# Moving a batch's prefixes, places and list scatters into the following turn, and taking the first unit table from one batch less

## What was changed

In the loop, a batch closed in turn t has its `prefixes` and `places` in turn t+1: on TensorE behind the second `seg`, on VectorE behind `y(0)`. Its scatters go in two halves, behind the first gate and behind `norm2`. `KNOWN` is 5 instead of 6. In the last turn (`LAST_SSD`, turn 17) GpSimd gathers the first two units ahead of its gates; the transposes, the copy to SBUF and the weight copies of unit 0 stand within that turn; the unit table stands at the end of turn 16.

```diff
-KNOWN = 6
+KNOWN = 5
+def listed_turn(t):
+    g = t - 5 if t <= LAST_SSD else t - 4
+    return (batch(g), g) if 0 <= g < NG else (None, None)
...
 # SyncE: turn 17's store behind the first two id loads
+            sp.wait_ge(s_mm, (XT + ZT) * NG)
             turn(0, 0, 0, body)
+            store(LAST_SSD, *groups(LAST_SSD))
             store(NG + 2, *groups(NG + 2))
...
 # GpSimd, list_tokens
-                def list_tokens():
+                def list_tokens(part=None):
...
-                    for j in range(GS * (g5 + 1 - first)):
+                    for j in range(n) if part is None else range(part * n // 2, (part + 1) * n // 2):
...
 # GpSimd, turn 17
+                    for p in range(2):
+                        pool.wait_ge(s_st[p], CREDIT + 16 * (KNOWN - p))
+                    pool.wait_ge(s_mm, (XT + ZT) * NG)
+                    for v in range(2):
+                        gather_unit(0, 0, v, 0)
                     gate_y(0)
                     gate_y(1)
                     rms()
-                    for p in range(2):
-                        pool.wait_ge(s_st[p], CREDIT + 16 * (KNOWN - p))
-                    gather_unit(0, 0, 0, 0)
                     gate_y(2)
                     gate_y(3)
                     norm2()
-                    gather_unit(0, 0, 1, 0)
+                    list_tokens()
                     return
 # GpSimd, other turns
                 gate_y(0)
+                list_tokens(0)
                 rms()
                 gate_y(1)
                 if t + 2 < NG:
                     gather(t + 2)
                 gate_y(2)
                 norm2()
+                list_tokens(1)
                 gate_y(3)
-                list_tokens()
                 if t + 1 < NG:
                     norm1(t + 1)
...
 # ScalarE, end of turn 17 (and no longer behind the loop)
                     copy_side()
+                    copy_x(0)
...
 # TensorE, turn 17
                     seg(1)
+                    prefixes()
                     cbx(1)
...
                     side_back()
+                    transpose_x(0, 0)
                     out_product(0)
 # TensorE, other turns
                 project(1)
                 seg(1)
+                prefixes()
                 y(0)
...
                 y(3)
-                prefixes()
 # TensorE, behind the loop
-            pe.wait_ge(s_sdc, NG + 1)
-            transpose_x(0, 0)
...
 # VectorE, turn 17
-                    early_units()
                     weights(0)
                     weights(1)
+                    places()
                     y(0)
...
                     weights(3)
+                    dve.wait_ge(s_wc, n_w)
+                    dve.wait_ge(s_early, 1)
+                    unit_weights(0, 0, 0, 0)
                     residual(0)
 # VectorE, other turns
                 y(0)
+                places()
...
                     clip(t + 1)
-                places()
+                if t + 1 == LAST_SSD:
+                    early_units()
 # VectorE, behind the loop
-            unit_weights(0, 0, 0, 0)
             unit_weights(0, 0, 1, 1)
```

More of the change, by code:

```diff
@@ L73 @@
 ROWS = 32
-STEPS = dict(norm=3, quant=2, clip=3, tap=10, soft=9, ssd=4, h1=2, pick1=1, pick2=8, find=6)
+STEPS = dict(norm=3, quant=2, clip=3, tap=10, soft=9, ssd=4, h1=2, pick1=1, pick2=6, place=2, find=6)
 def wait(eng, sem, value):
@@ L136, in groups, with pipeline @@
     return (t - k if 0 <= t - k < NG else None for k in range(5))
-def pipeline(body):
-    for t in range(LAST_SSD + 1):
+def pipeline(body, turns=LAST_SSD + 1):
+    for t in range(turns):
         body(t, *groups(t))
@@ L444, in body @@
                     sp.dma_start(hr_by_seq[:, GS * g5:GS * (g5 + 1), :], hr[:, g5 % 2, :, :]).then_inc(s_st[g5 % 2], 16)
-            pipeline(body)
+            pipeline(body, LAST_SSD)
             experts_sp(sp, body)
@@ L526, in norm2 @@
                     nc.gpsimd.tensor_tensor(shift2[:, :], minus2[:, :], rstd2[:, :], ALU.mult).then_inc(s_nr2, 1)
-                def list_tokens():
-                    if batch(g5) is None:
+                def list_tokens(part=None):
+                    of, g = listed_turn(t)
+                    if of is None:
                         return
-                    b, first = batch(g5)
-                    p = b % 2
-                    if g5 == 0:
+                    b, first = of
+                    n, p = GS * (g + 1 - first), b % 2
+                    if g == 0:
                         pool.wait_ge(s_fill, 80)
                     pool.wait_ge(s_dest, CREDIT + b + 1)
-                    for j in range(GS * (g5 + 1 - first)):
+                    for j in range(n) if part is None else range(part * n // 2, (part + 1) * n // 2):
                         nc.gpsimd.indirect_dma_start(
@@ L875, in body, with copy_x @@
                 sum_rows()
+            def copy_x(unit):
+                act.wait_ge(f_t, unit + 1)
+                nc.scalar.copy(fx_a[:, :], tp[:, 0:TL])
+                for n in range(2):
+                    last = nc.scalar.copy(fx_b[n * DB:(n + 1) * DB, :], tp[0:DB, TL:2 * TL])
+                last.then_inc(f_x, 1)
             rounded(0)
@@ L883, in _ @@
             before = [0]
[L885 to L891, removed]
             def gelus(m, i, v, unit):
@@ L913, in _ @@
             act.wait_ge(s_wc, n_w)
-            copy_x(0)
             normed2, squares, from_tp, copy_side, exp_logits = body(NG + 2, *groups(NG + 2))
@@ L958, in _, with transpose_x @@
             pe.wait_ge(s_prep, 1)
+            def transpose_x(v, turn_):
+                pe.wait_ge(f_g[v], 16 * UT * (turn_ + 1))
+                for t in range(UT):
+                    nc.tensor.transpose(tp[:, t * P:(t + 1) * P], xg[:, v, t, D:D + P], ident[:, :])
+                    last = nc.tensor.transpose(tp[0:DB, TL + t * P:TL + (t + 1) * P], xg[:, v, t, D + P:2 * D], ident[:, :])
+                last.then_inc(f_t, 1)
             def body(t, g1, g2, g3, g4, g5):
@@ L1100, in prefixes @@
                 def prefixes():
-                    if batch(g5) is None:
+                    of, g = listed_turn(t)
+                    if of is None:
                         return
-                    b, first = batch(g5)
-                    n = GS * (g5 + 1 - first)
+                    b, first = of
+                    n = GS * (g + 1 - first)
                     pe.wait_ge(s_oh, CREDIT + b + 1)
                     wait(pe, s_dest, CREDIT + b)
-                    wait(pe, s_h1, 2 * cap(t - 2))
+                    wait(pe, s_h1, 2 * cap(t - 3 if t <= LAST_SSD else t - 2))
                     if b == BATCHES - 1:
@@ L1525, in pick @@
                     v.tensor_copy(ohu[:, at, :], oh[:, 0:n5, 1, :])
+                    link.end()
                 def places():
-                    if b5 is None:
+                    of, g = listed_turn(t)
+                    if of is None:
                         return
-                    p, link = b5 % 2, chains["pick2"]
-                    dve.wait_ge(s_pf, b5 + 1)
-                    link(tt(dst[:, 0:n5, :], misc[:, PFC:PFC + n5 * NE].rearrange("p (j e) -> p j e", j=n5), oh[:, 0:n5, 0, :],
+                    b, first = of
+                    n, p, link = GS * (g + 1 - first), b % 2, Chain(dve, ch["place"], b, STEPS["place"])
+                    dve.wait_ge(s_pf, b + 1)
+                    link(tt(dst[:, 0:n, :], misc[:, PFC:PFC + n * NE].rearrange("p (j e) -> p j e", j=n), oh[:, 0:n, 0, :],
                             ALU.mult))
-                    link(v.tensor_reduce(dest[:, 0:n5], dst[:, 0:n5, :], AX.X, ALU.add))
+                    link(v.tensor_reduce(dest[:, 0:n], dst[:, 0:n, :], AX.X, ALU.add))
                     link.end()
-                    wait(dve, s_sc[p], listed(p, b5))
-                    dve.wait_ge(s_oh, CREDIT + b5 + 1)
+                    wait(dve, s_sc[p], listed(p, b))
+                    dve.wait_ge(s_oh, CREDIT + b + 1)
                     tt(acc[:, :], acc[:, :], more[:, :], ALU.add)
-                    if b5 == KNOWN:
+                    if b == KNOWN:
                         tt(early[:, 0, :], misc[0:1, PFC:PFC + NE], base_e[:, :], ALU.subtract)
-                    if b5 == BATCHES - 1:
-                        tt(lst[:, 0, :], misc[0:1, PFC + n5 * NE:PFC + (n5 + 1) * NE], base_e[:, :], ALU.subtract)
-                    v.tensor_copy(desti[:, p, 0:n5], dest[:, 0:n5]).then_inc(s_dest, 1)
+                    if b == BATCHES - 1:
+                        tt(lst[:, 0, :], misc[0:1, PFC + n * NE:PFC + (n + 1) * NE], base_e[:, :], ALU.subtract)
+                    v.tensor_copy(desti[:, p, 0:n], dest[:, 0:n]).then_inc(s_dest, 1)
                 if t > LAST_SSD:
@@ L1805, in _ @@
             pipeline(body)
-            dve.wait_ge(s_wc, n_w)
-            dve.wait_ge(s_early, 1)
-            unit_weights(0, 0, 0, 0)
             unit_weights(0, 0, 1, 1)
```

## The program it belongs to

```python
h = tok_ref(x, weight)                              # rounded embedding rows
h = h + attn_ref(layernorm(h), ...)                 # projection, conv, SSD, gate, RMS, out projection
h = h + ffn_ref(layernorm(h), ...)
# ffn_ref
route_c = argmax(softmax(h @ Wsc + bsc)); route_u = argmax(softmax(h @ Wsu + bsu))
dropped = rank of the token in its expert, by confidence, >= N / 4
out = expert_mix(h, route_c, W1c, ...) + dropped * expert_mix(h, route_u, W1u, ...)
```

## Baseline

| | before |
|---|---|
| time, median of 3 | 1068.1 us (1067.28 to 1074.15) |
| the profiled execution | 1069.56 us, span 1067.8 us, mean granted clock 0.962 |
| PE busy | 922.9 us (86%) |
| DVE busy | 678.0 us (63%) |
| ACT busy | 583.9 us (55%) |
| POOL busy | 531.8 us (50%) |
| list scatters (`list_c<-tok,desti`) | x64, 65.7 us busy on POOL, 1027 ns each |
| chain that ended last | PE 39%, DVE 25%, ACT 13%, issue 12%, POOL 8% |

### One profiled run, no edit

One profiled execution on the slowest core, in us unless ns is written; L12 is line 12 of the kernel. 1 busy time (PEld: TensorE's weight loads), 2 busy tenths in 40 slices (PEclk: granted clock), 3 DMA queues, 4 the chain that ended last, 5 costly groups with the idle time before them and its releaser, 6 DMA issues.

```text
span 1067.8 us, 19889 instructions
## 1 busy us (share of the span) xinstructions
PE 922.9 (86%) x5743; PEld 600.0 (56%) x5744; DVE 678.0 (63%) x1999; ACT 583.9 (55%) x1196; POOL 531.8 (50%) x638
## 2 busy tenths in 40 slices
PE   0678899888988988899989788899988999999985
PEld 0233455455544554555455556677776676767774
DVE  3678999898898988989879614566671221212120
ACT  3657887787768877887685344323332323233330
POOL 6322436356354373561523517443437777775452
PEclk9899999999899999999898789999998999999997
DMA  4910011011101110110000122123431212222220
GB/s 111 319 51 9 16 46 44 4 47 46 46 3 45 46 48 1 47 46 31 3 31 31 49 62 80 49 80 116 139 88 45 70 49 66 56 62 74 69 58 22
DMA packets 50001, 61.54 MB, mean 58 GB/s; under 512 B 22524, under 2 KB 41688, under 8 KB 49412
## 3 DMA queue, kind: packets, MB, share of 16 engines
q0 software_dynamic: 16704, 30.54, 9.9%
q1 hardware_dynamic: 28580, 24.93, 7.7%
q10 hardware_dynamic: 4640, 5.13, 1.6%
HBM read 36.24 MB, written 25.92 MB: 58 GB/s over the span
## 4 chain that ended last, share of the span: by engine, by line
PE 39%; DVE 25%; ACT 13%; issue 12%; POOL 8%; DMA 2%; DVEq 0%; ACTq 0%; POOLq 0%
DVE xbc L1432 9%; PE cx L1217 6%; PE yb L1217 5%; PE mm L1205 4%; PE mm L1201 4%; PE mm L1055 4%; PE mm L1059 3%; PE sg L1201 3%; POOL list_c L537 3%; POOL list_u L573 2%; DVE mix L1452 2%; ACT rows_s L745 2%; DMA xg<-hr_dram,ids 2%; ACT h L692 2%; PE sg L973 2%
## 5 line engine op out<-in xcount | busy, mean ns | idle before, releaser
L1432 DVE SCALAR_TENSOR_TENSOR xbc<-mm,cw,xbc 128x508 f32<-128x508 f32 (+2 forms) x231 | 168.5, 740 | 32.0 <-ACT xbc L720 26.5
L1055 PE MATMUL mm<-xt_a,win_a 128*128 128x512 f32 x248 | 142.7, 658 | 36.5 <-DVE xbc L1432 27.1
L901 ACT ACTIVATE ht<-mm,b1s 128x256 f32<-128x256 f32 x102 | 44.7, 472 | 222.3 <-PE sg L1205 219.7
L512 POOL TENSOR_TENSOR ybuf<-ybuf,zs 128x384 f32<-128x384 f32 x64 | 68.7, 1073 | 108.7 <-DVE ybuf L1465 108.5
L589 POOL DMA_INDIRECT xg<-hr_dram,ids x80 | 81.1, 1013 | 80.5 <-DVE res L1759 44.8
L608 POOL DMA_INDIRECT out_dram<-osb,ids_s x80 | 82.3, 1028 | 64.2 <-DVE osb L1769 44.9
L720 ACT ACTIVATE xbc<-mm,cb,cw 128x512 f32<-128x512 f32 x77 | 56.6, 775 | 102.2 <-PE mm L1059 102.2
L1769 DVE TENSOR_TENSOR osb<-cx,res 128x192 f32<-128x192 f32 x40 | 14.2, 356 | 128.4 <-PE cx L1217 119.1
L1201 PE MATMUL mm<-fx_a,w1a_t 128*128 128x256 f32 x240 | 81.7, 423 | 13.7 <-issue 7.6
L1205 PE MATMUL mm<-fx_b,w1b_t 64*128 64x256 f32 x240 | 85.2, 436 | 0.0
L1205 PE MATMUL sg<-fx_b,w1b_t 64*128 64x256 f32 x240 | 85.2, 436 | 0.0
(11 more groups left out here) (275 smaller groups left out, 2051.2 us busy)
## 6 DMA issues: line engine op xcount, KB each, us to landing
hr_dram<-hr SPq DMA_DIRECT2D x16, 768.0 KB, 3.5
w2s<-in_w2c_dram SPq DMA_DIRECT2D x4, 576.0 KB, 8.6
w2s_u<-in_w2u_dram ACTq DMA_DIRECT2D x4, 576.0 KB
list_c<-fill SPq DMA_DIRECT2D x2, 1032.0 KB, 12.3
list_u<-fill SPq DMA_DIRECT2D x2, 1032.0 KB, 18.4
w1a<-in_w1c_dram SPq DMA_DIRECT2D x4, 384.0 KB, 7.1
w1a_u<-in_w1u_dram ACTq DMA_DIRECT2D x4, 384.0 KB
xg<-hr_dram,ids POOLq DMA_INDIRECT x80, 3.1
```

Of the source, the lines that this page charges most:

```text
L1055: mmul(tile_bank(g2, m)[:, :], win_a[:, column(m):column(m) + P], xt_a[:, p, :], start=True, stop=False)
L1432: ins = stt(out=dst_[:, :, back:L], in0=src[:, :, 0:L - back], scalar=cw[:, m, TAPS - 1 - back:TAPS - back], in1=dst_[:, :, back:L], op0=A ...
```

## Expected

The prediction took the recurrent turns to be bound by a ring of waits, with the late norm in the chain. It summed 9 us over six pairs, 1 for the table and 3 for the first unit to 13: forecast 1055 us, range 1044 to 1067.

## Timing with the edit

Faster: a run takes 1.6% less time than it did.

| | before | after |
|---|---|---|
| time, median | 1071.12 us (4 runs, 1067.28 to 1076.56) | 1056.16 us (4 runs, 1051.53 to 1056.85) |
| ratio | | 0.9843, 95% interval 0.9805 to 0.9881 |
| span of the profiled execution | 1067.8 us | 1055.1 us |
| mean granted clock | 0.962 | 0.964 |

The account below looks back on a forecast made before the run.

Parts of the forecast that it names:

- a ring of waits: Recurrent stage: two turns take 70.80 us, TensorE busy 62.03; waits run through PE, ScalarE, VectorE and GpSimd, neither engine full.
- every second norm is about 3 us late: At a batch's close: the next norm runs only behind eight list scatters on GpSimd, making xn about 3 us late.
- Splitting the scatters halves the delay: Recurrent turns: four scatters start in idle time ahead of rms, four ahead of the last gate, halving the next norm's delay.
- TensorE's 1.12 us stall: End of every second turn: PE waits 1.12 us for VectorE's batch count; moving the prefix products takes that away.
- 1.5 us a pair: Recurrent turns: of 1.1 plus about half of xn's 3 us, 1.5 us a pair survives, 9 us over six pairs.
- The table: Last recurrent turn: the table of early units no longer waits for a count of the same turn, saving 1 us.
- the early start of the first unit: Last recurrent turn: first unit's gather, transposes and weight copies come before its end; 3 us of a 3.7 us lag goes.
- The strongest way to the other side: Leftover turns and late gates: first gathers and eight scatters hold GpSimd while PE waits, 1080 us; slower by over 1%: 0.06.

## Review

### Why the prediction was right in its total and wrong in some of its terms

The forecast was 1055 us (1044 to 1067), a gain of 13; 1056.16 was measured, a gain of 12.7 us between the profiled spans and 15.0 between the medians. The gain lies in the recurrent turns, and its main cause is that the next group's norm no longer stands behind the list scatters on GpSimd: at full clock a pair of turns went from 70.96 to 68.82 us, which over ten turns would be 10.7 of the 12.8 us that they gained. The kernel keeps this gain only because the batch's prefix products also left the boundary between two turns, where the TensorE clock fell behind them. With these products alone put back there, the changed kernel took 1064.92 us (0.9951 of the kernel before, 0.9917 to 0.9984, against 0.9843, 0.9805 to 0.9881), and its five batch turns, the turns behind a batch, ran at a mean clock of 0.91 or 0.95. Why the clock falls behind them is open. What moving the products brings while the norm is still late was not run.

- Two turns are a ring of waits in which neither engine is full, and every second norm is about 3 us late behind eight scatters. Right in kind, and somewhat too large. In ten turns ScalarE waited for the late norm four times before, 8.8 us together, and not once after; the delay was 1.3 to 2.5 us each. The prediction took the delay as the distance between two starts of `xn` (ScalarE's normalised rows), and one of the two starts, 458.74 us, is that of the last three of its four steps; the first began at 458.29. The Trainium skill, "TensorE: Matmul & The Clock Gate", section "Architectural detail: the array is 16× 32×32, not 1× 128×128", has GpSimd as a strict first-in, first-out queue in each of its cores. The trace agrees, as the norm's first step began at 455.42 us, right behind the last scatter (453.93 us, 1.42 us long).
- Splitting the scatters halves the delay. The split is not what did it, and the delay went whole. With the places early but the scatters in one block again the kernel took 1057.17 us; the waits for the norm shrank from as much as 2.5 us to 0.2 because the block started 4 us earlier in the turn.
- TensorE's 1.12 us stall goes, and is a gain of its own. This step failed. At full clock a batch turn took 35.32 us with the stall and the norm free, and 35.22 without the stall. What the boundary costs is the clock: with the norm free, batch turns 7 to 13 in which it fell there took 36.7 to 38.8 us. The prediction had no term for that. In the one trace with about 1 us of needless products in the stall's place the clock fell in the same turns, so the stall alone does not explain the fall.
- 1.5 us a pair, 9 us over six pairs. Too small: turns 5 to 16, six pairs, went from 422.45 to 409.33 us, 13.1 us. Over turns 7 to 16 it is 2.6 us a pair, of which 2.1 is seen at full clock; the rest is turns that no longer run at a lower one (turn 15: 37.02 us at 0.91 before, 33.97 at 1.00 after). The prediction's two terms, 1.1 for the stall and 1.5 for the norm, also add up to 2.6 before it cut them to 1.5, but that is chance: the stall was worth 0.1 and the norm 2.0.
- The table is worth 1 us and the early start of the first unit another 3. This failed. With the last turn put back as it was the kernel took 1055.18 us, no slower. The first hidden product does start earlier: 0.9 us ahead of the last statistics of turn 17, where it started 3.7 us behind them. But turn 17 grew from 36.35 to 38.71 us at a clock of 0.70 and turn 18 shrank from 24.05 to 20.79. The first unit began 1.1 us earlier than with the last turn put back (595.45 against 596.56 us), and the fourth 1.5 us later (648.78 against 647.33).
- The strongest way to the other side, GpSimd held by the first gathers and the scatters, at 1080 us. Its mechanism is there, but small: the first gathers waited 6.8 us for their token numbers, and GpSimd's first gate of turn 17 started 29.7 us after VectorE's read of the side values in turn 16, against 27.3 with the last turn put back. Turns 17 and 18 together took 59.50 us all the same, where they took 60.40 before.

So errors cancelled, and that the total is so close is in part luck: the recurrent turns gave 13 us where 9 were counted, and the last turn gave none where 4 were counted. Moving the scatters alone, which by the prediction's reasoning should have brought a good part of the gain (1.5 of 2.6 us a pair before its cut), brought nothing measurable (1067.69 us, ratio 0.999, 0.9966 to 1.0014): it freed the norm, but the clock then fell to a mean of 0.91 in two batch turns and 0.95 in one, and the last turns took back what was left.

### What to carry to other kernels

Where engines form a ring, a wait taken out on one of them may come back as a lower TensorE clock elsewhere in the turn, as it did here when the scatters alone were moved; compare turns of equal granted clock to see what a wait costs, and turns of different clock to see what the clock costs. Try small products whose input is made late in the turn in the next turn, between large ones, rather than at the boundary; in this kernel that place was worth 8.8 us. And when work moves off a late point, look at when the mover lets everything behind it start: here the earlier places, not the split of the scatters, freed the norm.

### What the runs showed of the hardware that was not expected

- With the scatters alone moved, a batch turn took 35.32 us at a clock of 1.00 and 38.1 to 38.3 us at a mean of 0.91, with the same products in the same order; one group of four inside it took 0.91 or 1.65 us.
- Filling 1.1 us of idle time with four 128x64 products did not keep the clock up in the trace taken; turns 9, 11 and 13 fell as without them. In the changed kernel the same prefix products, between the segment sums and the `y` product, left it at 1.00 in nine of ten turns. With them at the boundary and all else equal, it fell behind them in all five batch turns.
